# From token-major to slot-major dispatch in a mixture-of-experts layer: rows gathered by slot, outputs added and scattered back tile by tile

## The chip, the cores and the metric

One core of one Trainium2 chip. The metric is the device time of one execution in microseconds (us), the median over the runs; the kernel before has 825.24 (three runs, 820.98 to 825.40). One more execution was profiled: it took 828.35, of which 826.5 are the span from the first to the last instruction.

## The reference

`x` is 4 batches of 1024 tokens of 256 values in float32. The first half normalises `x`, multiplies it with a 256x256 matrix and adds one of 256 "patch" rows that a scan over the context has made; the result is added to `x` (called x1 here). The second half is a mixture of eight experts:

```python
logits = clip(xf @ Wr)                       # xf: normalised x1, 4096 tokens; 8 experts
top_v, top_i = top_k(logits, 2)
pos = rank of each (token, choice) within its expert, in token order
kept = pos < cap                             # cap = 1280 slots per expert
xe[expert, pos] = xf[token]                  # 8 x 1280 rows, empty slots zero
ye = (silu(xe @ W1) * (xe @ W3)) @ W2        # 256 -> 1024 -> 256
out[token] += weight * kept * ye[expert, pos]
return x1 + out
```

The weights of the two choices come from their two logits by a softmax. Everything counts in float32: each matmul of the experts is done as three, high x high, high x low and low x high, on values split into a high part (`float32r`) and the rest.

## The kernel before

It is written engine by engine, each with its own list of instructions and semaphores between them; nothing reorders them. A token is one row of one partition: batch b is 8 tiles (`j`) of 128 tokens.

**The way to the experts.** Per batch TensorE turns the normalised rows (`turn`), multiplies them and adds the patch rows (`attend`), turns the second normalisation and multiplies it with Wr (`route`). VectorE adds the residual, takes statistics, chooses two experts (`choose`) and, from counts that TensorE sums over the partitions (`offsets`), finds each token's slot (`place`). The batches overlap: in the round of batch b TensorE attends batch b and routes batch b - 1, and VectorE places batch b - 2. `place` writes the slot numbers `sidx`; POOL (GpSimd) then scatters the normalised rows into a table of 10240 slots in memory, 16 indirect DMAs of 128 rows a batch (L608 to L618). SP had filled that table with zeros early on (L468).

**The experts.** Expert e has ten tiles of 128 slots in three chunks: tiles 0 and 1, 2 to 5, and 6 to 9. Its count of tokens decides how many are worked on; the trace shows 9, 10, 7, 10, 7, 10, 6 and 7 tiles for experts 0 to 7. With seven tiles the second chunk has three (384 columns) and the third two (256); with six there is no third chunk. SP loads a chunk's rows (`load_rows`, L484), TensorE turns them (`turn_rows`, L987), ScalarE and VectorE split them (`high_rows`, `low_rows`). Then for each of eight blocks f of the hidden layer: 12 matmuls, silu on ScalarE (`sg`), product on VectorE (`hm`, L1406), high part on ScalarE (`act_h`, L788), low part on VectorE (`act_l`, L1396). TensorE may be two blocks ahead of `hm`. After the blocks come the y tiles, 24 matmuls each. ScalarE copies them out of PSUM (`ys`, L824) and stores them over the slots' rows (L828). The rows of the next chunk are turned between y tiles.

The weights of an expert come in six pieces of 128x1024. SP loads them into three buffers, POOL splits each into two halves of a weight buffer: `w_hi` (L584) and `w_lo` (L586). There are two weight buffers, so the pieces of expert e + 1 wait until expert e - 1 has done its last y tile (L580), and all six are then split in a row.

**The last stage.** When the experts' outputs are stored, POOL gathers them token by token into weight buffers that are no longer needed: first each token's lower slot (32 DMAs, L640), then, when those outputs are known to be there, the higher one (32 more, L648). VectorE adds them with their weights to x1 (`weigh`, L1373), and SP stores the result (L519). Which wait is right for the last batches is worked out from the counts (`shift`, `more`, `due`).

Of the kernel before, what the change touches and what calls it, by code (L numbers as in the profile page):

```python
# [27 lines left out]
P = 128  # L28
# [42 lines left out]
def depool_moe(nc, x, ctx_in, lens, w_in, b_in, g_res, g_init, w_r, w1, w3, w2, out):  # L71
# [16 lines left out]
    ZR = 4  # L88
    NZ = E * CAP // (P * ZR)
# [26 lines left out]
    def stores_of(c, filled):  # L116


        n = len(tiles_of(c, filled))
        pair = 1 if c == 1 and filled == LEAST or c == 2 and n == 2 else 2  # L120
        return [list(range(t, min(t + pair, n))) for t in range(0, n, pair)]
# [44 lines left out]
    slots = nc.dram_tensor("expert_slots", [E * CAP, D], F32).ap()  # L166

    ctx = ExitStack()
    with ctx:  # L169
# [7 lines left out]
        xs = sb("xs", [P, B * J, D])  # L177
# [3 lines left out]
        gidx = sb("gidx", [P, B, TOP_K, J], I32)  # L181
        wts = sb("wts", [P, TOP_K, B, J])
        swap = sb("swap", [P, B, J])
        more = sb("more", [P, 3, B])
        shift = sb("shift", [P, 3, 1])
        needs = sb("needs", [1, NC - 1], I32)
        ends = sb("ends", [P, 2, B])
        unmet = sb("unmet", [1, NC - 1, B - 1])
        unmet_sum = sb("unmet_sum", [1, NC - 1])
        due = sb("due", [P, 2, B], I32)  # L190
        counts = sb("counts", [1, E], I32)
        run = sb("run", [P, E])
        ed = sb("ed", [P, B, J])
        kept = sb("kept", [P, TOP_K, B, J])
# [31 lines left out]
        sidx = se("sidx", [P, B, TOP_K, J], I32)  # L226
        cx = se("cx", [P, 2, B, DG])
# [8 lines left out]
        zeros = se("zeros", [P, ZR * D])  # L236
# [46 lines left out]
        gslot = se("gslot", [P, TOP_K, J])  # L283
        early.close()
# [7 lines left out]
        rows = [sm(f"rows{c}", [P, n // P, D]) for c, (_, n) in enumerate(CHUNKS)]  # L292

# [5 lines left out]
        act_l = sm("act_l", [P, KF, 512], F32R)  # L299
        sg = [sm(f"sg{i}", [P, 512]) for i in range(2)]  # L300
        hm = [sm(f"hm{i}", [P, 512]) for i in range(2)]
        ys = [sm(f"ys{i}", [P, 2, D]) for i in range(2)]
        mid.close()


        def as_rows(w):
            return w[:].bitcast(F32).rearrange("p v k f -> p (v k f)" if len(w.shape) == 4 else "p k d -> p (k d)")\
                       .rearrange("p (t d) -> p t d", d=D)
        free13, free13l, free2, free2l = (as_rows(w) for w in (wh[0][0], wl[0][0], wh[0][1], wl[0][1]))


        low_at = [free13[:, 0:J], free13[:, J:2 * J], free13l[:, 0:J], free13l[:, J:2 * J]]
        high_at = [free2, free2l, free13[:, 0:J], free13[:, J:2 * J]]
# [8 lines left out]
        p_tot = ps[:, 2, 0:2 * E].rearrange("p (a e) -> p a e", a=2)  # L322

# [13 lines left out]
        zeros_set = sem("zeros_set")  # L337
        filled = sem("filled")
        scattered = [sem(f"scattered{b}") for b in range(B)]
        needs_ready = sem("needs_ready")  # L340
# [51 lines left out]
        sidx_ready = sem("sidx_ready")  # L392
# [13 lines left out]
        ys_ready = sem("ys_ready")  # L406
        stored = [sem(f"stored{i}") for i in range(2)]
        due_ready = sem("due_ready")
        low_in = [[sem(f"low_in{b}_{h}") for h in range(2)] for b in range(B)]
        high_in = [[sem(f"high_in{b}_{h}") for h in range(2 if b + 1 < B else J)] for b in range(B)]  # L410
        low_summed = sem("low_summed")
        summed = sem("summed")
        out_done = sem("out_done")

        SMALL = 5 * 16
        SCATTERED = 16 * TOP_K * J
# [3 lines left out]
        def stores(pairs, i):  # L420

            return (pairs + 1 - i) // 2
# [16 lines left out]
        def _(sp):  # L439
# [25 lines left out]
            for n in range(NSTAGE):  # L465
                load_piece(0, n, first=True)
            sp.wait_ge(zeros_set, 1)
            sp.dma_start(slots.rearrange("(n p r) d -> p n (r d)", p=P, r=ZR),  # L468
                         zeros[:, :].unsqueeze(1).to_broadcast([P, NZ, ZR * D])).then_inc(filled, 16)
# [3 lines left out]
            def wait_scatters(c):  # L473

                sp.wait_ge(scattered[0], SCATTERED)
                need = sp.value_load(needs[0:1, c:c + 1], min_val=1, max_val=B) if c < NC - 1 else B
                for b in range(1, B):
                    if c < NC - 1:
                        with sp.If(need > b):
                            sp.wait_ge(scattered[b], SCATTERED)  # L480
                    else:
                        sp.wait_ge(scattered[b], SCATTERED)

            def load_rows(e, c, again):  # L484
                c0, n = CHUNKS[c]
                if again:
                    sp.wait_ge(rows_in[c], 16 * e)
                    sp.wait_ge(xt_done[c], e)
                src = slots[bass.ds(e * CAP + c0, n), :].rearrange("(t p) d -> p t d", p=P)
                sp.dma_start(rows[c][:, :, :], src).then_inc(rows_in[c], 16)  # L490

            def expert_loads(e, more):

                load_rows(e, 1, True)
                if more:
                    load_rows(e + 1, 0, True)
                else:
                    sp.wait_ge(xt_done[0], E)
                    sp.dma_start(rows[0][:, :, :], slots[0:CHUNKS[0][1], :].rearrange("(t p) d -> p t d", p=P))\
                      .then_inc(rows_in[0], 16)  # L500
# [968 lines left out]
```

## Time and profile before

| | us |
|---|---|
| median of three runs | 825.24 |
| the profiled execution | 828.35 |
| its span | 826.5 |
| TensorE matmuls busy | 701.4 (85%) |
| VectorE busy | 390.2 (47%) |
| POOL busy | 319.6 (39%) |
| ScalarE busy | 277.6 (34%) |
| mean granted clock of TensorE | 0.935 of full |

Busy times are shares of the whole span and mix stages with different limits. The slices of the page are 20.7 us wide and tell the stages apart: the way to the experts fills slices 0 to 7, the experts 9 to 37. Rows of the timeline show the start, the duration, the engine, the line and the tiles; in square brackets stands how long the engine had been idle before and what released it. The end of a matmul is modelled, and spans on POOL are rough.

### The profile page before, as it was taken

The numbers are of one execution on the slowest core, as the hardware profiler recorded it, in microseconds if no ns is written. First come the engines' busy times: TensorE is split into PE (matmuls) and PEld (weight loads), VectorE is DVE, ScalarE is ACT, GpSimd is POOL, SyncE is SP. The second block draws the span as 40 slices with busy tenths as digits, with TensorE's granted clock in tenths as the row PEclk, the third lists the DMA queues.
The fourth block names the chain that finished last, engine by engine and source line by source line (L and its number), as shares of the span: only waits on it lengthen the run. The fifth ranks groups of instructions, "written<-read, shape, count | busy, mean of one in ns | idle before, by whom it ended". The sixth has DMA issues, their size and how long they took to land. (4 is left out here: it accounts for less than half of the span.)

```text
span 826.5 us, 12249 instructions
## 1 busy us (share of the span) xinstructions
PE 701.4 (85%) x4518; PEld 640.3 (77%) x4518; DVE 390.2 (47%) x859; ACT 277.6 (34%) x632; POOL 319.6 (39%) x252
## 2 busy tenths in 40 slices
PE   2797997629998899979989999899799989989900
PEld 1356886627998788979988999898789988889900
DVE  7859675613444442274263342534542353234652
ACT  3634662312332242234333332333233333234300
POOL 4515177766406300180081004504600081067784
PEclk9998996678999999999999999999999999999965
DMA  7960023327303130022231302231203021134355
GB/s 262 418 265 1 8 103 108 113 86 243 139 13 98 40 114 27 28 82 69 102 92 53 115 13 72 77 129 42 82 22 128 13 90 52 36 103 116 109 186 165
DMA packets 46706, 82.98 MB, mean 100 GB/s; under 512 B 5411, under 2 KB 33193, under 8 KB 45964
## 3 DMA queue, kind: packets, MB, share of 16 engines
q1 hardware_dynamic: 31372, 56.46, 19.6%
q0 software_dynamic: 6144, 16.62, 6.6%
q10 hardware_dynamic: 9088, 8.65, 3.1%
q8 instruction: 50, 0.82, 0.4%
q14 instruction: 52, 0.43, 0.2%
HBM read 50.16 MB, written 31.72 MB: 99 GB/s over the span
## 5 line engine op out<-in xcount | busy, mean ns | idle before, releaser
L1406 DVE TENSOR_TENSOR hm<-sg,ps 128x256 f32<-128x256 f32 (+3 forms) x184 | 97.6, 531 | 317.3 <-ACT sg L804 313.7
L584 POOL CAST w_hi<-stage 128x1024 fp32r<-128x1024 f32 x48 | 56.8, 1183 | 355.2 <-PE ps L1015 339.4
L1013 PE MATMUL ps<-xl_later,w_hi 128*128 128x512 f32 (+3 forms) x480 | 169.0, 352 | 0.1
L1015 PE MATMUL ps<-xh_later,w_lo 128*128 128x512 f32 (+3 forms) x480 | 168.3, 351 | 0.0
L1014 PE MATMUL ps<-xh_later,w_hi 128*128 128x512 f32 (+3 forms) x480 | 168.1, 350 | 0.0
L1013 PE MATMUL ps<-w_lo,act_h 128*128 128x256 f32 x528 | 153.7, 291 | 13.5 <-DVE act_l L1396 12.9
L804 ACT ACTIVATE sg<-ps 128x256 f32<-128x256 f32 (+3 forms) x184 | 86.6, 471 | 231.9 <-PE ps L1015 226.7
L1014 PE MATMUL ps<-w_hi,act_h 128*128 128x256 f32 x528 | 150.5, 285 | 0.0
L1015 PE MATMUL ps<-w_hi,act_l 128*128 128x256 f32 x528 | 150.3, 285 | 0.0
L1396 DVE TENSOR_TENSOR act_l<-hm,act_h 128x256 fp32r<-128x256 f32 (+3 forms) x184 | 144.0, 785 | 12.2 <-ACT act_h L788 8.6
L586 POOL TENSOR_TENSOR w_lo<-stage,w_hi 128x1024 fp32r<-128x1024 f32 x48 | 116.9, 2435 | 3.8
L1013 PEld LDWEIGHTS ps<-w_lo,act_h 128*128 128x128 f32 x528 | 102.9, 195 | 16.8 <-issue 15.5
L1014 PEld LDWEIGHTS ps<-w_hi,act_h 128*128 128x128 f32 x528 | 102.5, 194 | 0.1
L1015 PEld LDWEIGHTS ps<-w_hi,act_l 128*128 128x128 f32 x528 | 102.4, 194 | 0.0
L788 ACT ACTIVATE act_h<-hm 128x256 fp32r<-128x256 f32 (+3 forms) x184 | 92.0, 500 | 23.2 <-DVE hm L1406 20.3
L1015 PEld LDWEIGHTS ps<-xh_later,w_lo 128*128 128x128 f32 x480 | 90.3, 188 | 8.7
L1013 PEld LDWEIGHTS ps<-xl_later,w_hi 128*128 128x128 f32 x480 | 90.3, 188 | 8.4 <-issue 0.3
L1014 PEld LDWEIGHTS ps<-xh_later,w_hi 128*128 128x128 f32 x480 | 90.4, 188 | 8.2
L1013 PE MATMUL ps<-xl_first,w_hi 128*128 128x256 f32 x256 | 76.2, 298 | 17.1 <-DVE hm L1406 13.5
L615 POOL DMA_INDIRECT expert_slots<-hn,sidx x64 | 62.5, 976 | 42.7 <-ACT hn L709 23.5
L1014 PE MATMUL ps<-xh_first,w_hi 128*128 128x256 f32 x256 | 74.1, 289 | 2.3 <-issue 2.3
L824 ACT ACTIVATE ys<-ps 128x256 f32<-128x256 f32 x66 | 25.3, 384 | 147.2 <-PE ps L1015 144.9
(200 smaller groups left out, 852.3 us busy)
## 6 DMA issues: line engine op xcount, KB each, us to landing
stage<-in_L_ffn_W_dram SPq DMA_DIRECT2D x48, 512.0 KB, 4.8
expert_slots<-zeros SPq DMA_DIRECT2D x1, 10240.0 KB, 41.0
rows<-expert_slots SPq DMA_DIRECT2D x16, 512.0 KB, 4.0
expert_slots<-ys ACTq DMA_DIRECT2D x26, 256.0 KB, 2.3
xs<-in_x_dram SPq DMA_DIRECT2D x4, 1024.0 KB, 11.1
out_dram<-xs SPq DMA_DIRECT2D x11, 256.0 KB, 3.5
rows<-expert_slots SPq DMA_DIRECT2D x9, 256.0 KB, 2.8
expert_slots<-ys ACTq DMA_DIRECT2D x14, 128.0 KB, 1.9
```

The source lines that it names most:

```text
L584: pool.tensor_copy(hi, src).then_inc(w_hi, 1)
L586: pool.tensor_tensor(lo, src, hi.bitcast(F32), ALU.subtract).then_inc(w_ready, 1)
L615: pool.indirect_dma_start(slots, bass.IndirectOffsetOnAxis(ap=sidx[:, b, k, j:j + 1], axis=0), hn[:, b * J + j, :], None, bounds_check=E * ...
L788: act.activation(act_h[:, f, 0:n], hm[f % 2][:, 0:n], ACT.Copy).then_inc(ah_ready, 1)
L804: act.activation(sg[f % 2][:, 0:n], p_g[f % 2][:, 0:n], ACT.Silu).then_inc(sg_ready, 1)
L824: act.activation(ys[i][:, t - together[0], :], p_y[t % 2], ACT.Copy)\
L1013: pe.matmul(o, ah, bl, start=first, stop=False)
L1014: pe.matmul(o, ah, bh, start=False, stop=False)
L1015: return pe.matmul(o, al, bh, start=False, stop=last)
L1396: dve.tensor_tensor(act_l[:, f, 0:n], hm[f % 2][:, 0:n], act_h[:, f, 0:n].bitcast(F32), ALU.subtract).then_inc(al_ready, 1)
L1406: dve.tensor_tensor(hm[f % 2][:, 0:n], sg[f % 2][:, 0:n], p_u[f % 2][:, 0:n], ALU.mult)\
```

## The change

The order of work is turned from "where does each token go" to "which token is in each slot".

- After `place`, a slot number is split into a lane (its low 7 bits) and a tile (the rest). `lanes` makes a one-hot of the lane (128 x 16 x 128), `tokens` one of the tile times the token's number plus one (128 x 16 x 80). TensorE multiplies the two, 16 small matmuls a batch (`find_slots`), and the sum over batches (`found`) gives for each lane and tile the token plus one, or zero. From it come the row to read (an empty slot reads row 0) and the row to write (an empty slot's number lies out of bounds and is left out).
- SP stores x1 into the output, and the normalised rows into a table `normed_rows` of 4096 rows of 260 values, the last four of which carry the number of the first expert and both weights.
- POOL gathers the rows of a tile from that table (ten DMAs an expert), gathers the running sums from the output (ten), and after VectorE's add scatters them back (ten). The sums of an expert are gathered after all scatters of the one before have landed. Between these DMAs POOL splits the six weight pieces in four lots.
- VectorE finds the slots' weights (`weigh_rows`, three small operations a chunk) and adds y, weighted, from PSUM to the sums (`add`); ScalarE's copies and stores of y are gone.
- The zero fill, the scatter of rows, SP's row loads, the last gathers and sums, and SP's final stores are gone. At the end SP waits for all scatters.

```diff
+            def lanes(b):
+                ch.settle()
+                dve.tensor_tensor(lane_hot[:, :, :],
+                                  iota_s[:, 0:P].unsqueeze(1).to_broadcast([P, TOP_K * J, P]),
+                                  digit_f[:, 0, :].unsqueeze(2).to_broadcast([P, TOP_K * J, P]),
+                                  ALU.is_equal).then_inc(lane_hot_ready, 1)
+            def tokens(b):
+                ch.link(dve.tensor_tensor(tile_hot[:, :, :],
+                                          iota_s[:, 0:E * YT].unsqueeze(1).to_broadcast([P, TOP_K * J, E * YT]),
+                                          digit_f[:, 1, :].unsqueeze(2).to_broadcast([P, TOP_K * J, E * YT]),
+                                          ALU.is_equal))
+                dve.scalar_tensor_tensor(tile_tok[:, :, :],
+                                         token[:, :].unsqueeze(2).to_broadcast([P, TOP_K * J, E * YT]),
+                                         float(b * S), tile_hot[:, :, :], ALU.add, ALU.mult)\
+                   .then_inc(tile_tok_ready, 1)
...
+            def find_slots(b):
+                pe.wait_ge(lane_hot_ready, b + 1)
+                pe.wait_ge(tile_tok_ready, b + 1)
+                for k in range(TOP_K):
+                    for j in range(J):
+                        mm = pe.matmul(p_slot, lane_hot[:, k * J + j, :], tile_tok[:, k * J + j, :],
+                                       start=(k == j == 0), stop=(k + 1 == TOP_K and j + 1 == J))
+                mm.then_inc(slots_done, 1)
...
                     first(b, m)
                     if m == 0 and b >= 2:
                         offsets(b - 2)
+                    if m == PAIRS - 1 and b >= 2:
+                        find_slots(b - 2)
                     second(b - 1, m)
             offsets(B - 2)
             second(B - 1, 1)
             second(B - 1, 2)
+            find_slots(B - 2)
             second(B - 1, 3)
...
+            find_slots(B - 1)
             turn_rows(0, 0)
...
+            lanes(B - 2)
+            tokens(B - 2)
+            weights(0, B - 1)
+            found(B - 2)
 
             choose(B - 1)
             place(B - 1)
+            weights(B - 1, B)
+            lanes(B - 1)
+            tokens(B - 1)
+            found(B - 1)
+            dve.tensor_scalar(read_row[:, :], taken[:, :], 1.0, -1.0, ALU.max, ALU.add).then_inc(read_row_ready, 1)
...
+            pool.wait_ge(read_row_ready, 1)
+            pool.wait_ge(hn_stored, 16 * 2 * B)
+            gather_rows(0, 0)
+            gather_rows(0, 1)
+            pool.wait_ge(write_row_ready, 1)
+            for e in range(E):
+                if e:
+                    scatter_sums(e - 1, 2)
+                    splits(e + 1, range(0, 1))
+                gather_sums(e, 0)
+                gather_sums(e, 1)
+                if e + 1 < E:
+                    gather_rows(e + 1, 0)
+                gather_rows(e, 2)
+                if not e:
+                    splits(e + 1, range(0, 1))
+                splits(e + 1, range(1, 2))
+                scatter_sums(e, 0)
+                if e + 1 < E:
+                    gather_rows(e + 1, 1)
+                splits(e + 1, range(2, 4))
+                gather_sums(e, 2)
+                splits(e + 1, range(4, NPIECE))
+                scatter_sums(e, 1)
+            scatter_sums(E - 1, 2)
...
+                    def add(c, filled, tiles, t):
+                        tile = tiles[t]
+                        dve.wait_ge(y_done, YT * e + tile + 1)
+                        if t == 0:
+                            dve.wait_ge(sums_in[c], 16 * CHUNKS[c][1] // P * (e + 1))
+                            dve.wait_ge(weight_ready, 3 * (made_before(e, c) + 1))
+                        dve.scalar_tensor_tensor(sums[:, tile, :], p_y[t % 2], weight[:, tile:tile + 1],
+                                                 sums[:, tile, :], ALU.mult, ALU.add)\
+                           .then_inc(added, counted(c, filled, t))
```

`gather_sums(e, 0)` begins with `pool.wait_ge(scattered, 16 * YT * e)`; `scatter_sums` waits per tile for `added`, and `counted` lets the last tile that is worked on release all places behind it. In VectorE's `mlp` the adds stand after the last `act_l` of a chunk: in the first chunk `add` of tile 0, then `low_rows(e, 1)`, `weigh_rows(e, 1)` and the second add; in the second `low_rows(e, 2)`, `weigh_rows(e, 2)` and its adds. `weigh_rows(e + 1, 0)` stands in the second chunk, after `low_rows(e + 1, 0)`. TensorE's third and later y tiles wait for `added` where they waited for `ys_ready`.

## Rows read from the trace of the kernel before

**Rows 1.** The page's slices, busy tenths of TensorE in 40 equal slices.
```profile
PE   2797997629998899979989999899799989989900
```

**Rows 2.** Timeline of TensorE, 786 to 790: start us, us, engine, line, tiles.
```profile
786.85 0.28 PE L1015 MATMUL ps<-w_hi,act_l 128*128 128x256 f32 x1
```

**Rows 3.** Timeline of TensorE, 100 to 195, with idle before and its releaser.
```profile
108.20 1.06 PE L929 MATMUL ps<-wr,fT 128*128 128x8 f32 x8
...
136.10 1.95 PE L903 MATMUL ps<-ident,hn 128*128 128x128 f32 x8
...
142.94 3.42 PE L929 MATMUL ps<-wr,fT 128*128 128x8 f32 x16
...
150.58 1.09 PE L991 MATMUL ps<-ident,rows 128*128 128x128 f32 x4
154.04 0.55 PE L1013 MATMUL ps<-xl_first,w_hi 128*128 128x256 f32 x1 [2.37 <-issue]
...
187.92 1.97 PE L991 MATMUL ps<-ident,rows 128*128 128x128 f32 x8 [17.02 <-DMA rows<-expert_slots]
```

**Rows 4.** The page's groups, POOL: busy us, mean ns, then idle before.
```profile
L584 POOL CAST w_hi<-stage 128x1024 fp32r<-128x1024 f32 x48 | 56.8, 1183 | 355.2 <-PE ps L1015 339.4
...
L586 POOL TENSOR_TENSOR w_lo<-stage,w_hi 128x1024 fp32r<-128x1024 f32 x48 | 116.9, 2435 | 3.8
...
L615 POOL DMA_INDIRECT expert_slots<-hn,sidx x64 | 62.5, 976 | 42.7 <-ACT hn L709 23.5
```

**Rows 5.** Timeline of POOL in the last stage, 768 to 795.
```profile
768.75 2.08 POOL L632 DMA_INDIRECT w_hi<-expert_slots,gidx  x1 [0.30 <-issue]
...
787.85 7.21 POOL L632 DMA_INDIRECT w_lo<-expert_slots,gidx  x1 [0.31 <-issue]
```

**Rows 6.** Busy time by stretch, first chunks of experts 1 to 6; length, engines, clock.
```profile
253.70:274.20 20.50, 15.30 (x121) 14.48 (x120) 14.86 (x16) 6.46 (x17) 19.87 (x12) 1.00 0.29 84
...
sum 118.00, PE 91.84 PEld 87.22 DVE 80.90 ACT 37.65 POOL 113.26; mean PE 15.31 PEld 14.54 DVE 13.48 ACT 6.28 POOL 18.88
```

**Rows 7.** Timeline of TensorE in expert 0's first chunk, two matmuls 24 apart.
```profile
158.81 0.28 PE L1015 MATMUL ps<-xh_first,w_lo 128*128 128x256 f32 x1
...
161.64 0.28 PE L1015 MATMUL ps<-xh_first,w_lo 128*128 128x256 f32 x1
```

**Rows 8.** Timelines of VectorE and POOL in expert 1's first chunk.
```profile
258.42 0.42 DVE L1406 TENSOR_TENSOR hm<-sg,ps 128x256 f32<-128x256 f32 x1 [0.68 <-ACT sg L804]
258.75 2.63 DVE L1396 TENSOR_TENSOR act_l<-hm,act_h 128x256 fp32r<-128x256 f32 x1
...
258.71 2.39 POOL L586 TENSOR_TENSOR w_lo<-stage,w_hi 128x1024 fp32r<-128x1024 f32 x1
```

**Rows 9.** Groups by line and form, 192 to 216: expert 0's second chunk.
```profile
L1013 PE MATMUL ps<-xl_later,w_hi 128*128 128x512 f32 x32 | 12.6, 394 | 0.0
...
L1396 DVE TENSOR_TENSOR act_l<-hm,act_h 128x512 fp32r<-128x512 f32 x6 | 7.2, 1203 | 0.0
```

**Rows 10.** DMA issues: count, median us from issue to landing.
```profile
expert_slots<-hn,sidx POOLq DMA_INDIRECT x64, 2.4
```

**Rows 11.** The chain that ended last, near its end: start us, us.
```profile
814.63 4.23 DMA w_hi<-expert_slots,gidx
```

**Rows 12.** Timeline of VectorE on the way to the experts.
```profile
11.26 1.22 DVE L1111 TENSOR_TENSOR diag<-ident,bound 128x1024 f32<-128x1024 f32 x1
...
103.91 0.68 DVE L1212 TENSOR_TENSOR xs<-xs,ps 128x512 f32<-128x512 f32 x1
...
146.40 0.22 DVE L1231 TENSOR_SCALAR lg<-ps 128x64 f32<-128x64 f32 x1 [5.78 <-PE ps L929]
...
152.35 0.17 DVE L1268 TENSOR_TENSOR sidx<-gslot,over 128x16 int32<-128x16 f32 x1
```

**Rows 13.** Busy time by stretch, in TensorE's wait; the granted clock follows POOL's value.
```profile
184.50:187.90 3.40, 0.00 (x0) 0.00 (x0) 0.00 (x0) 0.00 (x0) 0.00 (x0) 0.50 0.79 234
```

**Rows 14.** Busy time by stretch: expert 4, seven tiles.
```profile
506.10:569.70 63.60, 61.05 (x473) 60.44 (x472) 27.82 (x54) 23.27 (x62) 21.44 (x13) 1.00 0.26 88
```

More of the change, by code:

```diff
@@ L114, in columns, with counted @@
         return max(turned(c, filled), 2 * P) if c + 1 == NC else len(tiles_of(c, filled)) * P
[L116 to L121, printed above, removed]
+    def counted(c, filled, t):
+        tiles = tiles_of(c, filled)
+        final = t + 1 == len(tiles) and c == (2 if filled > LEAST else 1)
+        return YT - tiles[t] if final else 1
     KINDS = [LEAST, LEAST + 2] + list(range(LEAST + 4, CAP // HALF_P + 1))
@@ L180, in depool_moe @@
         stage = [sb(f"stage{n}", [P, PW]) for n in range(NSTAGE)]
[L181 to L190, printed above, removed]
+        read_row = sb("read_row", [P, E * YT], I32)
+        write_row = sb("write_row", [P, E * YT], I32)
+        weight = sb("weight", [P, YT])
+        chosen = sb("chosen", [P, 2, max(n for _, n in CHUNKS) // P])
         counts = sb("counts", [1, E], I32)
         run = sb("run", [P, E])
-        ed = sb("ed", [P, B, J])
-        kept = sb("kept", [P, TOP_K, B, J])
         ident = sb("ident", [P, P])
@@ L484, in load_rows @@
[L484 to L500, printed above, removed]
-                load_rows(e, 2, True)
-                for n in range(NPIECE if more else 0):
-                    load_piece(e + 1, n)
@@ new lines, in store_extra @@
+            def store_extra(b):
+                dst = hn_rows[b * S:(b + 1) * S, D:D + EXTRA]
+                with nc.allow_non_contiguous_dma(reason="four words of each row"):
+                    sp.dma_start(dst.rearrange("(p j) d -> p j d", j=J), extra[:, b, :, :]).then_inc(hn_stored, 16)
+            for b in range(B):
+                store_x1(b)
+                store_hn(b)
+                if b + 2 == B:
+                    for n in range(NSTAGE):
+                        load_piece(1, n)
@@ L636, in _, with tiles_in @@
[L636 to L648 removed]
+            def tiles_in(c):
+                return range(CHUNKS[c][0] // P, sum(CHUNKS[c]) // P)
@@ new lines, in scatter_sums @@
+            def scatter_sums(e, c):
+                pool.wait_ge(sums_in[c], 16 * CHUNKS[c][1] // P * (e + 1))
+                for t in tiles_in(c):
+                    place = e * YT + t
+                    pool.wait_ge(added, place + 1)
+                    pool.indirect_dma_start(
+                        out_rows, bass.IndirectOffsetOnAxis(ap=write_row[:, place:place + 1], axis=0),
+                        sums[:, t, :], None, bounds_check=T - 1, oob_is_err=False).then_inc(scattered, 16)
@@ new lines, in splits @@
+            def splits(e, pieces):
+                if e < E:
+                    for n in pieces:
+                        split(e, n, e % 2, e >= 2)
+            pool.wait_ge(read_row_ready, 1)
[4 more added lines that the diff above has]
+            for e in range(E):
+                if e:
+                    scatter_sums(e - 1, 2)
[15 more added lines that the diff above has]
+                scatter_sums(e, 1)
@@ L1273, in place @@
-                ch.link(dve.tensor_tensor(run[:, :], run[:, :], p_tot[:, 1, :], ALU.add))
-                for i, e in enumerate((0, E - 1)):
-                    ch.step(dve.tensor_copy(ends[:, i, b:b + 1], run[:, e:e + 1]))
+                ch.link(dve.tensor_tensor(slot[:, :].rearrange("p (k j) -> p k j", k=TOP_K),
+                                          gslot[:, :, :], over[:, :, :], ALU.add))
+                ch.step(dve.tensor_scalar(digit[:, 0, :], slot[:, :], P - 1, None, ALU.bitwise_and))
@@ L1383, in _ @@
+            low_rows(0, 0)
+            weigh_rows(0, 0)
             for it in range(E // 2):
```

349 lines of the change are left out of this document (144 added, 205 removed).

## The prediction

> **What bounds the kernel now.** I read four views, the coarse one first. The page's slices show TensorE at nine tenths and more from slice 9 to slice 37, a gap at slice 8 and nothing in the last two [rows 1]: three stages with three limits.
>
> The timeline gives the two empty stretches their edges. TensorE's last matmul starts at 786.85 and takes 0.28 us [rows 2], and the span ends at 826.5: 39.4 us in which POOL gathers rows and VectorE sums them. At slice 8, TensorE stands for 17.02 us until 187.92 for rows of expert 0 [rows 3]; those loads wait for POOL's 64 scatters, 0.98 us each [rows 4] and 0.30 us apart, as the idle column of its timeline says [rows 5].
>
> In the expert loop I compared a stretch with its own work. The first chunk of experts 1 to 6 (gate and up on 256 columns, then one y tile: 96 + 24 matmuls) took 118.0 us in six [rows 6]. Unhindered, 24 such matmuls take 161.64 - 158.81 = 2.83 us, so 120 take 14.15 us and six chunks 84.9 us [rows 7]: 33.1 us are lost. The timeline says why: `act_l` (two operands in SBUF) takes 2.63 us where POOL's low part of a weight piece started just before it, while `hm` (one operand in PSUM) takes 0.42 us there [rows 8]. All six pieces of the next weights are split right there. Beside a chunk of 512 columns the same six splits stretch `act_l` to 1.20 us, and TensorE idles 0.0 us [rows 9].
>
> **The end.** The gathers and sums of the last stage go. After the last matmul there remain: VectorE's add of one y tile (0.42 us, as `hm`, which also reads one PSUM operand), then POOL's scatters. The last add releases places 6 to 9 of the last expert (it has seven tiles), so four scatters, 4 x (0.97 + 0.30) = 5.1 us, a landing of 2.4 us [rows 10], and SP's last wait, which I put at 0.3 us: 8.2 us in place of 39.4, so 31.2 less. Bounds: a spacing of 2.38 (the 2.08 us gather of [rows 5] and its 0.30) and a landing of 4.2 us (the longest on the chain, [rows 11]) make it 14.4, so 25 less; with 0.95 a scatter it is 32 less.
>
> **The way to expert 0.** Here the change adds work to a chain that was already the longest. Three terms:
> - Batch 0's slots are sought in the round of batch 2. After VectorE's residual at 103.9 [rows 12] (0.7 us) come `lanes` (2048 elements), some 1.7 us of stats and another residual, and `tokens` (twice 1280). The nearest row with two broadcast operands is 1.22 us for 1024 elements [rows 12], so 2.4 and 3.0 us. `tokens` is done at about 111.7; TensorE is through with its attention at 108.2 [rows 3] and then stands in `find_slots`, with the routing of batch 1 queued behind it. 16 matmuls at 0.12 us (the warm matmul of rows 7, 256 columns, so an upper estimate) end at 113.7: +5.5 us. For batch 1 the same comes while TensorE is still busy and VectorE waits for it: +0.3.
> - `find_slots` of batch 2 stands ahead of the last two routings. It waits for VectorE, which was through at 140.6 (146.40 - 5.78 [rows 12]) with three small operations that go; so 140.0, then 2.4 + 3.0 us, then 16 matmuls at the slow clock. The nearest rows are 0.24 us a transpose (1.95 for 8) and 0.21 a routing matmul [rows 3]: 3.8 us, so 149.2 where the routings had begun at 142.94 [rows 3]: +6.2.
> - Last batch: its logits, at 146.4 before [rows 12], come at 158.4. Slots were ready 6.1 us later (152.5 [rows 12]), so 164.5; digits and weights are eight small operations of 0.17, 1.3; `lanes` 2.4, `tokens` 3.0, `find_slots` 3.9, sum and read index two more, 0.4: 175.5. Two gathers 2.5, landing 3.0, and 3.5 us from the first transpose to the first matmul, as before (150.58 to 154.04 [rows 3]): 184.5 instead of 154.04.
>
> But the old kernel then stood at 170.9 for the second chunk's rows. The new one needs 16.9 us more (170.9 - 154.04), is at that place at 201.4 and finds its rows there, since POOL issued them at 183. So 201.4 against 187.9, +13.5. In that wait the granted clock was 0.50, the lower of its two levels, 1.2 GHz [rows 13]; a tile of 2.83 us that runs mostly at it costs some 2 us more (an estimate), which the new kernel does not pay there. Net **+11.5**. Bounds: `find_slots` free, and landing 2.4: +4. Its matmuls at twice these prices and a landing of 4.2: +22. The last batch's 1024 16-byte writes can start when its weights are there, about 166; `lanes` to `find_slots` hide nine microseconds of them, and what they took over that would be added.
>
> **The loop.** POOL's order now puts one split into an expert's first chunk and five behind it. 33.1 us over 36 splits is 0.92 us each. New: six splits in first chunks 5.5; two each in the 256-column third chunk of two experts 3.7; VectorE's new small weight operations behind a split 3; the first add of an expert waiting for its sums 3 in all. Together 16 instead of 33: **-17**. ScalarE loses its y copies and stores, which were not late; VectorE's 66 adds run while TensorE does the next tile. Bounds: only the first chunks pay, -28; all stalls stay and sums come late, +10. The zero fill goes too; the piece loads behind it on SP's queue wait for POOL's splits anyway.
>
> By the Trainium skill ("SBUF — State Buffer", Who interferes with whom) a VectorE instruction with two SBUF inputs and a GpSimd one that reads SBUF exclude each other for the whole instruction; the timeline agrees (2.63 against 0.42 us, [rows 8]). By that rule moving a split does not remove the block, and if no chunk absorbed it the -17 would be 0. The 512-column chunk absorbs it [rows 9], and the sum goes by that row.
>
> Sum: -31.2 + 11.5 - 17 = -36.7 against the profiled execution's 828.35 (span 826.5), so 791.7. That execution is 3.1 above the median of the runs, 825.24; from the median, **788.5**.
>
> **Rivals.**
> 1. The loop gives nothing: the stalls only move. For it: six splits remain, and `act_l` has two SBUF operands in every chunk. Against it: no idle in the 512-column chunk [rows 9]. Time: 825.24 - 31.2 + 11.5 = 805.5.
> 2. Sums come too late at a change of expert. The path is the last add 0.6 us after the old expert's end, four scatters 5.1, their landing or a split (3.6), two gathers 2.5, landing 3.0: 14.8 us, against an add due at 14.15 + 0.4. Behind the waiting add VectorE holds the second chunk's low rows, for which TensorE waits one tile later, so about 1 us is free. At 2.38 us a DMA and landings of 4.2 the path is 23.3 us: 7.7 too late for experts 3, 5 and 7, which follow one of six or seven tiles, and 1 to 3 for the others, which find one or two scatters left. That is 28 + 788.5 = 816.5. Against: the spacing was 1.27 in all of the 64 scatters.
> 3. Slower: POOL becomes the bound. It issues 240 indirect DMAs in the loop (30 an expert) and 42 splits of 3.65 us [rows 4], in order. At 1.27 a DMA that is 305 + 153 = 458 us in a loop of about 597 (from 184.5 to the matmuls' end, 787.1 + 11.5 - 17 = 781.6); an expert with seven tiles, 63.6 us now [rows 14], would need 60.0. It decides from (597 + 36.7 - 153) / 240 = 2.0 us a DMA. For it: gathers of 2.08 and 7.21 us beside VectorE's long run of sums [rows 5]. At 2.38 (2.08 + 0.30) POOL needs 724 us: 788.5 + 127 = 915. Against: the other gathers and all 64 scatters stayed near 0.97, and no such run of sums is left. The Trainium skill describes this starvation too ("SBUF — State Buffer", two separate sides: VectorE's two-port instructions keep GpSimd from writing descriptors, 620 ns becoming 3100). The timeline shows it for two gathers only [rows 5].
>
> **Numbers.** Forecast 0.70, rival 1 0.16, rival 2 0.06, rival 3 0.08. The forecast's own bounds (-32 + 4 - 28 and -25 + 22 + 10) are 769 and 832; all worst terms at once are unlikely. So faster by over 0.5% (4 us, about what a measurement here can tell) 0.87, within it 0.03, slower 0.10. The range 768 to 814 holds the forecast but for its worst corner, and rival 1.
>
> **What would show it.** TensorE's first `w_hi` matmul near 184, no wait for rows before the second chunk, and `find_slots` twice ahead of late routings; first chunks of experts 1 to 6 near 15 to 16 us; matmuls' end near 782 and about 8 us after it; POOL near 60% busy, indirect DMAs under 1.3 us apart. It is wrong if VectorE's add waits for sums, if TensorE waits for weights, or if POOL's spacing passes 1.5 us.

## The result, and the profile after

The changed kernel takes 791.3 us (median of four runs, 790.32 to 793.7) against 825.32 of the kernel before beside it: a ratio of 0.9601, interval 0.956 to 0.9642. The forecast was 788.5. The profiled executions are 790.32 (span 788.6) and 828.35 (span 826.5); cut at the same two places they compare as follows.

| stretch | before | after | difference | forecast |
|---|---|---|---|---|
| start to the second chunk's rows of expert 0 | 187.92 | 197.39 | +9.5 | +13.5 |
| from there to the last matmul's end | 599.2 | 579.6 | -19.7 | -19 (-17, and -2 for the clock) |
| from there to the span's end | 39.4 | 11.7 | -27.7 | -31.2 |
| span | 826.5 | 788.6 | -37.9 | -36.7 |

The sum is right within 1.2 us, but not its lines: two terms were 3.5 and 4 us off, in opposite directions, and the loop's is a sum of two misses. First the way to expert 0, on TensorE's timeline of the changed kernel (start us, us; in brackets the idle time before and what ended it).

```profile
108.47 2.20 PE L909 MATMUL ps<-tile_tok,lane_hot 128*128 128x80 f32 x16 [3.28 <-DVE tile_tok L1272]
110.47 3.56 PE L898 MATMUL ps<-wr,fT 128*128 128x8 f32 x16
...
140.90 0.19 PE L916 MATMUL ps<-tot,before 128*128 128x8 bf16 x1 [4.28 <-DVE tot L1230]
...
150.14 3.60 PE L909 MATMUL ps<-tile_tok,lane_hot 128*128 128x80 f32 x16 [2.12 <-DVE tile_tok L1272]
153.55 3.56 PE L898 MATMUL ps<-wr,fT 128*128 128x8 f32 x16
...
169.64 3.61 PE L909 MATMUL ps<-tile_tok,lane_hot 128*128 128x80 f32 x16 [8.27 <-DVE tile_tok L1272]
178.35 1.11 PE L973 MATMUL ps<-ident,rows 128*128 128x128 f32 x4 [5.10 <-DMA rows<-normed_rows,read_row]
180.77 0.55 PE L996 MATMUL ps<-xl_first,w_hi 128*128 128x256 f32 x1 [1.31 <-ACT xh_first L761]
197.39 1.04 PE L973 MATMUL ps<-ident,rows 128*128 128x128 f32 x8
```

L909 is `find_slots`, L898 a routing, L916 the sum of a batch's counts (`offsets`). Twice TensorE stands in front of the search (3.28 and 2.12 us) with a routing queued behind it, as foreseen; the last routings come at 153.55, which was 142.94 [rows 3]. At 197.39 nothing is waited for, where the kernel before waited 17.02 us.

The loop, by stretches: the first chunks of experts 1 to 6 (which [rows 6] shows for before), then everything from 197.39 to the last matmul's end; length, then busy time of TensorE, its weight loads, VectorE, ScalarE, POOL, the granted clock, the DMA share, GB/s.

```profile
265.01:281.04 16.03, 14.96 (x122) 14.54 (x121) 9.31 (x17) 5.74 (x16) 12.10 (x11) 1.00 0.29 90
...
sum 96.56, PE 88.89 PEld 86.26 DVE 51.80 ACT 34.68 POOL 73.00; mean PE 14.81 PEld 14.38 DVE 8.63 ACT 5.78 POOL 12.17
```
```profile
197.39:776.94 579.55, 561.89 (x3802) 526.31 (x3800) 286.60 (x530) 174.72 (x396) 372.36 (x302) 1.00 0.28 80
```

118.0 us became 96.56; at the rate of expert 0's steady matmuls they would be 84.9. The page's groups (busy us, mean ns; idle before, and what ended it) tell what did not happen:

```profile
L607 POOL DMA_INDIRECT out_dram<-sums,write_row x80 | 81.0, 1013 | 161.5 <-DVE sums L1401 147.0
L586 POOL DMA_INDIRECT rows<-normed_rows,read_row x80 | 79.2, 990 | 123.1 <-DVE read_row L1347 99.0
L596 POOL DMA_INDIRECT sums<-out_dram,write_row x80 | 84.2, 1052 | 25.5 <-issue 21.6
...
L1401 DVE SCALAR_TENSOR_TENSOR sums<-ps,weight,sums 128x256 f32<-128x256 f32 x66 | 31.8, 483 | 98.0 <-PE ps L998 97.4
```

VectorE's add (L1401) waited for y in 97.4 of its 98.0 us idle, hardly ever for sums; POOL's DMAs stayed near 1.0 us and POOL itself waited 147 us for those adds. So rivals 2 and 3 did not come about.

The end, on the timeline: the last matmul, the last add, the last four scatters.

```profile
776.66 0.28 PE L998 MATMUL ps<-w_hi,act_l 128*128 128x256 f32 x1
...
777.05 0.48 DVE L1401 SCALAR_TENSOR_TENSOR sums<-ps,weight,sums 128x256 f32<-128x256 f32 x1 [2.46 <-PE ps L998]
778.39 0.97 POOL L607 DMA_INDIRECT out_dram<-sums,write_row  x1 [2.03 <-DVE sums L1401]
...
782.22 0.97 POOL L607 DMA_INDIRECT out_dram<-sums,write_row  x1 [0.30 <-issue]
```

The add ends at 777.53, POOL begins 0.86 later, the four take 4.80, and 5.4 us lie between the last one's end and the span's.

### The profile page after: what moved, and what is told of

It is laid out like the page before. It is cut to its first block, busy times and chain, and to the rows that moved or that the text cites. A ratio compares the mean times of both kernels' runs of the same rounds, so it can differ in the third digit from the quotient of the medians.

```text
span 788.6 us, 12485 instructions
## 1 busy us (share of the span) xinstructions
PE 708.0 (90%) x4578; PEld 644.3 (82%) x4578; DVE 427.1 (54%) x922; ACT 251.5 (32%) x565; POOL 429.4 (54%) x366
## 4 chain that ended last, share of the span: by engine, by line
PE 74%; DVE 15%; issue 6%; ACT 2%; POOL 1%; DMA 1%; DVEq 0%; POOLq 0%; ACTq 0%
PE ps L996 21%; PE ps L998 20%; PE ps L997 20%; DVE act_l L1391 4%; PE ps L886 3%; PE ps L973 2%; DVE hm L1413 1%; PE ps L872 1%; PE ps L898 1%; PE ps L889 1%; ACT act_h L779 1%; ACT sg L788 1%; PE ps L909 1%; DVE st L1199 1%; DVE st L1151 1%
## 5 line engine op out<-in xcount | busy, mean ns | idle before, releaser
L607 POOL DMA_INDIRECT out_dram<-sums,write_row x80 | 81.0, 1013 | 161.5 <-DVE sums L1401 147.0
L996 PE MATMUL ps<-w_lo,act_h 128*128 128x256 f32 x528 | 151.5, 287 | 4.6 <-DVE act_l L1391 3.6
L997 PE MATMUL ps<-w_hi,act_h 128*128 128x256 f32 x528 | 148.9, 282 | 0.0
L586 POOL DMA_INDIRECT rows<-normed_rows,read_row x80 | 79.2, 990 | 123.1 <-DVE read_row L1347 99.0
L1391 DVE TENSOR_TENSOR act_l<-hm,act_h 128x256 fp32r<-128x256 f32 (+3 forms) x184 | 137.0, 746 | 12.5 <-ACT act_h L779 6.4
L996 PEld LDWEIGHTS ps<-w_lo,act_h 128*128 128x128 f32 x528 | 100.4, 190 | 7.4 <-issue 6.2
L997 PEld LDWEIGHTS ps<-w_hi,act_h 128*128 128x128 f32 x528 | 100.5, 190 | 0.1
L998 PEld LDWEIGHTS ps<-w_hi,act_l 128*128 128x128 f32 x528 | 100.4, 190 | 0.0
L596 POOL DMA_INDIRECT sums<-out_dram,write_row x80 | 84.2, 1052 | 25.5 <-issue 21.6
L779 ACT ACTIVATE act_h<-hm 128x256 fp32r<-128x256 f32 (+3 forms) x184 | 91.9, 500 | 14.5 <-DVE hm L1413 12.3
L1401 DVE SCALAR_TENSOR_TENSOR sums<-ps,weight,sums 128x256 f32<-128x256 f32 x66 | 31.8, 483 | 98.0 <-PE ps L998 97.4
## 6 DMA issues: line engine op xcount, KB each, us to landing
xs<-in_x_dram SPq DMA_DIRECT2D x4, 1024.0 KB, 11.7
```

The costliest lines, as they stand in the source:

```text
L586: pool.indirect_dma_start(rows[c][:, t - CHUNKS[c][0] // P, :], None, hn_rows, bass.IndirectOffsetOnAxis(ap=read_row[:, place:place + 1], ...
L596: pool.indirect_dma_start(sums[:, t, :], None, out_rows, bass.IndirectOffsetOnAxis(ap=write_row[:, place:place + 1], axis=0), bounds_check ...
L607: pool.indirect_dma_start(out_rows, bass.IndirectOffsetOnAxis(ap=write_row[:, place:place + 1], axis=0), sums[:, t, :], None, bounds_check ...
L779: act.activation(act_h[:, f, 0:n], hm[f % 2][:, 0:n], ACT.Copy).then_inc(ah_ready, 1)
L996: pe.matmul(o, ah, bl, start=first, stop=False)
L997: pe.matmul(o, ah, bh, start=False, stop=False)
```

## Experiments

My theory had three parts: the loop gains by where POOL's splits stand; the way to expert 0 loses by the order of search and routing; the end is a row of issues. The main rival was that the loop's gain comes from what went (the y copies, stores and row loads), with the stalls only moved. Loops below run from the second chunk's rows of expert 0 to the last matmul's end.

**splits_first**, from the changed kernel: from expert 1 on, the splits go back to the expert's start.

```diff
                 gather_sums(e, 0)
-                gather_sums(e, 1)
                 if e + 1 < E:
                     gather_rows(e + 1, 0)
+                if e:
+                    splits(e + 1, range(1, NPIECE))
+                gather_sums(e, 1)
...
+                if not e:
+                    splits(e + 1, range(1, 2))
```
(and likewise for the other splits behind it.)

> The changed kernel with one part undone: from expert 1 on, all six splits stand at the expert's start again (one behind the last scatters, five behind the first two sums and the next expert's first rows). Theory, the loop term: a split beside a chunk of 256 columns costs TensorE about 2 us, wherever the rows come from, so the first chunks of experts 1 to 6 go back from 96.6 us to between 112 and 118, and the time from 791.3 to 807 to 813. Rival: the loop's gain came from the y copies, the stores and the row loads that went, not from the order of the splits; then the first chunks stay near 97 and the time within 3 us of 791.

Measured: 811.13 us, ratio 0.9792 (0.9749 to 0.9835); loop 598.6, the old kernel's 599.2 again; the first chunks of experts 1 to 6 together:

```profile
sum 115.70, PE 92.77 PEld 87.48 DVE 78.06 ACT 34.75 POOL 96.53; mean PE 15.46 PEld 14.58 DVE 13.01 ACT 5.79 POOL 16.09
```

**before_spread**, the opposite, from the kernel before:

```diff
+                if again and n == 1:
+                    pool.wait_ge(y_done, YT * (e - 1) + 2)
```


> The kernel before with the loop part alone: from expert 2's weights on, the second to sixth split wait until the y tiles of the first chunk are done, so one split is left in a first chunk. Theory: the first chunks of experts 1 to 6 go from 118 us to about 97, the chunk of 512 columns absorbs the five, and the time goes from 825.3 to 803 to 808. Rival: the stalls only move to the next chunk, since its low part reads two operands in SBUF too; then the first chunks shrink but the time stays above 820.

Measured: 800.6 us, ratio 0.9658 (0.9607 to 0.971); loop 568.0, first chunks:

```profile
sum 90.13, PE 86.75 PEld 85.34 DVE 37.58 ACT 36.27 POOL 20.64; mean PE 14.46 PEld 14.22 DVE 6.26 ACT 6.05 POOL 3.44
```

Both say that the place of the splits is the loop's gain (but for the clock's 2 us), and nothing that the change removed. More than expected was in it: 31 us in the old kernel, where the changed one has 19.7. One split was left in each of these first chunks, and in five of the six it cost next to nothing (72.67 us in five, 14.53 each). The sixth, expert 5's, took 17.46: TensorE waited there for an `hm` whose silu began late, and why it did is not shown. The split's timeline in expert 2, and then that of the changed kernel, whose split comes behind the scatters:

```profile
345.63 2.42 POOL L588 TENSOR_TENSOR w_lo<-stage,w_hi 128x1024 fp32r<-128x1024 f32 x1
...
346.60 0.42 DVE L1408 TENSOR_TENSOR hm<-sg,ps 128x256 f32<-128x256 f32 x1 [11.66 <-ACT sg L806]
348.35 0.42 DVE L1398 TENSOR_TENSOR act_l<-hm,act_h 128x256 fp32r<-128x256 f32 x1
```
```profile
356.95 2.38 POOL L555 TENSOR_TENSOR w_lo<-stage,w_hi 128x1024 fp32r<-128x1024 f32 x1
...
357.11 2.51 DVE L1391 TENSOR_TENSOR act_l<-hm,act_h 128x256 fp32r<-128x256 f32 x1
...
360.20 0.38 PE L996 MATMUL ps<-xl_first,w_hi 128*128 128x256 f32 x1 [1.08 <-DVE hm L1413]
```

1.1 us into the chunk VectorE has no low part to make yet, and the split is over before the first (348.35). 3.6 us into it, it catches one for 2.51 us, `hm` behind it is late, and TensorE waits 1.08.

**routes_first**, from the changed kernel:

```diff
-            find_slots(B - 2)
             second(B - 1, 3)
+            find_slots(B - 2)
```
(and likewise in the rounds before; `found` moves into the next `choose`).

> The changed kernel with the slot search moved behind the routing it stood ahead of, for batches 0 and 2 (and 1), and VectorE's sum of the found slots moved into the next batch's choice. Theory: it is the order that cost 5.3 us in batch 2's round and about 6 ahead of the last routings, and not the search itself; the last batch's choice starts near 150 instead of 157, the first matmul of expert 0 near 172 instead of 180.8, and the time is 781 to 785 instead of 791.3. Rival: the rows are not there earlier because the stores of the normed rows or the clock set the start; then the first matmul stays above 178 and the time above 788.

Measured: 785.09 us, ratio 0.9492 (0.9449 to 0.9535), 9 us lower by the two ratios than the changed kernel. On its timeline batch 2's counts, the last routings and the first matmul of expert 0 (175.45, where near 172 was expected):

```profile
141.29 0.19 PE L916 MATMUL ps<-tot,before 128*128 128x8 bf16 x1 [3.86 <-DVE tot L1232]
...
148.22 3.42 PE L898 MATMUL ps<-wr,fT 128*128 128x8 f32 x16
151.50 3.61 PE L909 MATMUL ps<-tile_tok,lane_hot 128*128 128x80 f32 x16
...
175.45 0.55 PE L996 MATMUL ps<-xl_first,w_hi 128*128 128x256 f32 x1 [1.31 <-ACT xh_first L761]
```

The routings come 5.3 us earlier than in the changed kernel's profile, and still 5.3 later than in the kernel before (142.94). The places where TensorE sums a batch's counts say why. In the kernel before, batch 2's stand at 136.02:

```profile
136.02 0.19 PE L937 MATMUL ps<-tot,before 128*128 128x8 bf16 x1 [5.93 <-DVE tot L1248]
```

| us, between starts on TensorE | before | changed | routes_first |
|---|---|---|---|
| batch 0's counts to batch 1's (95.94; 92.84; 95.20) | 20.45 | 28.30 | 26.25 |
| batch 1's to batch 2's (116.39; 121.14; 121.45) | 19.63 | 19.76 | 19.84 |
| batch 2's to the last routings | 6.92 | 12.65 | 6.93 |

The order made the whole loss ahead of the last routings. In batch 0's search it made less: with the routing first, 5.8 of 7.9 us stay in these profiles. There batch 1's last routings are reached 14.63 us after the counts instead of 12.26, and the search behind them takes 3.39 us at a granted clock of 0.53. So with this order batch 2's search is hidden, and batch 0's is not.

**split0_later**, from the changed kernel: the first split too goes behind the gathers.

```diff
-                    splits(e + 1, range(0, 1))
...
-                if not e:
-                    splits(e + 1, range(0, 1))
-                splits(e + 1, range(1, 2))
+                splits(e + 1, range(0, 2))
```


> The changed kernel with the first split also moved out of the first chunk, behind the gathers of an expert. Theory: that one split makes nearly all of the 11.7 us still lost in the first chunks of experts 1 to 6 (96.6 against 84.9 us unhindered); they come down to 86 to 90, the later chunks absorb it, and the time is 782 to 785. Rival: what is left in the first chunks comes from the descriptors of the scatters and gathers that POOL writes there; then they stay above 94 and the time within 2 us of 791. Second rival: POOL comes late with the weights of short experts, and TensorE waits for them at an expert change.

Measured: 797.49 us, ratio 0.9638 (0.9595 to 0.968): slower, if anything. The first chunks fell to 90.75, as expected, but the loop is 582.1. TensorE's waits name the place (us in all, times, the longest): the y matmuls wait for low parts.

```profile
PE ps L993 <- DVE act_l L1388: 13.9, 12, 2.2
```

In the changed kernel that was 3.6 us in six, the longest 1.74. Ten of the twelve waits here are in the loop (11.3 us). The other two are in expert 0:

```profile
195.99 4.45 DVE L1388 TENSOR_TENSOR act_l<-hm,act_h 128x256 fp32r<-128x256 f32 x2
...
197.74 2.42 POOL L555 TENSOR_TENSOR w_lo<-stage,w_hi 128x1024 fp32r<-128x1024 f32 x1
```
```profile
198.09 0.35 PE L993 MATMUL ps<-w_lo,act_h 128*128 128x256 f32 x1 [0.77 <-DVE act_l L1388]
...
200.58 0.55 PE L993 MATMUL ps<-w_lo,act_h 128*128 128x256 f32 x1 [1.91 <-DVE act_l L1388]
```

The splits met the last two low parts of a chunk, for which the y matmuls wait with nothing else to do: 2.7 us (0.77 and 1.91). This edit leaves expert 0's order as it was, and the changed kernel's first chunk there took 16.62 us, this one 20.87. In this execution the granted clock was still 0.62 from 185 to 187, where the changed kernel's was 1.00 from 185.2, so the low parts came later and met a split that they had just missed there. So my second theory: a split's price goes by its place within a chunk.

**four_splits**: splits 0 to 3 in one run behind the gathers.

```diff
-                    splits(e + 1, range(0, 1))
...
-                splits(e + 1, range(1, 2))
+                if not e:
+                    pool.wait_ge(y_done, 1)
+                splits(e + 1, range(0, 4))
...
-                splits(e + 1, range(2, 4))
```

> The changed kernel with the first four splits in one run behind the gathers, so that they begin when a first chunk's y tiles are at hand (in expert 0 held until its first y tile is done), and none beside the last low parts of the second chunk. Theory, the price of a split goes by its place in a chunk: beside the last low part before the y tiles it is 2 to 4 us, since nothing is left to do, beside the gate and up matmuls of a chunk of 384 or 512 columns nothing. Then the first chunks of experts 1 to 6 stay near 90, TensorE's waits for act_l at the y tiles (13.9 us in 12 with the split moved alone) fall below 5, and the time is 5 to 7 below the changed kernel: ratio 0.951 to 0.954. Rival: what is saved in one place is paid in another, because POOL has 61 us of work for experts of 57 to 65 us; then the ratio stays at 0.959 or above.

Measured: 794.52 us, ratio 0.965 (0.9605 to 0.9696), loop 579.6: the rival's figure. The waits for `act_l` fell to 2.9 us as the theory said, but those for `hm` rose to 12.1 (4.3 with the split moved alone, 10.5 in the changed kernel), and VectorE's timeline in expert 2 shows a thing that I had priced too low:

```profile
390.61 2.32 DVE L1371 TENSOR_TENSOR weight<-chosen 128x2 f32<-128x2 f32 x1
392.84 0.54 DVE L1411 TENSOR_TENSOR hm<-sg,ps 128x384 f32<-128x384 f32 x1
```

An add of two columns (0.16 us alone) stood 2.32 us beside a split, with the 384-column chunk's `hm` behind it, for which TensorE waited 2.74.

**dense** takes these small operations away (one weight an expert in each row, copied by ScalarE).

```diff
-    EXTRA = 4
+    EXTRA = E
...
+                act.activation(weight[:, first:first + n], rows[c][:, :, D + e], ACT.Copy).then_inc(weight_ready, 1)
```

> The changed kernel with VectorE's three small weight operations a chunk gone: a row of the normed rows carries one weight for each of the eight experts (8 words in place of 4), and ScalarE copies the column of the expert. Theory: these operations read two operands in SBUF and stand up to 2.3 us behind a split of POOL (mean 0.89 us where 0.16 is their length alone), and VectorE's next work late with them; without them the expert loop is 2 to 5 us shorter and the ratio 0.954 to 0.958. Rival: they stood where VectorE had time, and ScalarE's copies or the longer stores cost as much; then the ratio stays at 0.960.

Measured: 792.55 us, ratio 0.961 (0.957 to 0.9651), loop 578.8: no gain, the rival: in the changed kernel's order these operations stand where VectorE has time.

**order_only**: routes_first, with the splits held by waits and one more wait of POOL at the start (that of routes_ge, below).

```diff
+                pool.wait_ge(y_done, YT * e + 1)
+                splits(e + 1, range(0, 3))
                 gather_rows(e, 2)
                 scatter_sums(e, 0)
+                pool.wait_ge(y_done, YT * e + 3)
+                splits(e + 1, range(3, NPIECE))
+                gather_sums(e, 2)
                 if e + 1 < E:
                     gather_rows(e + 1, 1)
...
```


> The changed kernel with the routings ahead of the slot searches, POOL's products behind the first comparisons, and the splits held by waits: three behind a first chunk's first y tile, three behind the second chunk's first y tile, so that none stands beside the low parts of a 256-column first chunk or ahead of a chunk's y tiles. The small weight operations stay. Theory: a split costs nothing where the kernel before with its splits spread had none of it (its loop took 568.0 us, the changed kernel's 579.6), so the loop is 570 to 575 us and the ratio 0.937 to 0.943. Rival: POOL's share decides, the loop stays near 579 and the ratio at 0.949 to 0.953; second rival: TensorE waits for the third chunk's rows, which are now gathered behind three splits, in the experts with seven tiles.

Measured: 783.2 us, ratio 0.9516 (0.9468 to 0.9564), loop 577.7. But one wait of TensorE makes 11.2 of it:

```profile
PE ps L995 <- DVE xl_later L1356: 11.2, 1, 11.2
```

It is in expert 7, and it is rival 2 of the prediction: VectorE's first add waits 14.2 us for sums, and behind it stand the second chunk's low rows. Expert 6 has six tiles, the shortest, and the held splits made POOL late. Without it the loop is 566.5, below what was expected. **combined**, the same with dense:

> Both: the new order of order_only and the weights of dense. Theory: the small weight operations are what is left beside the splits in the second chunk, so the loop comes to 567 to 571 us, the last matmul ends near 745, and the ratio is 0.930 to 0.937. Rival: with one of the two in place the other gives nothing, and the ratio is that of the better of the two.

Measured: 780.99 us, ratio 0.9469 (0.9428 to 0.951), loop 576.5 with the same 11.2. The intervals overlap: what dense adds stays open.

**order_last**: the two gathers that stood behind the late splits go ahead of them, into POOL's idle time.

```diff
+                gather_sums(e, 2)
+                if e + 1 < E:
+                    gather_rows(e + 1, 1)
                 pool.wait_ge(y_done, YT * e + 3)
                 splits(e + 1, range(3, NPIECE))
-                gather_sums(e, 2)
```


> The order of order_only with two things exchanged: the third chunk's sums and the next expert's second rows are gathered ahead of the last three splits, in the 6 to 10 us in which POOL stood waiting there, and not behind them. Theory: TensorE's one wait of 11.2 us in expert 7 (VectorE's first add of the expert waits for sums that POOL gathers late, after an expert of six tiles) falls to 0 to 2 us, nothing else moves, the loop is 567 to 570 us in place of 577.7, and the ratio is 0.937 to 0.942. Rival: the later splits now stand beside the 256 columns of the third chunk in the two experts of seven tiles and cost there what is saved; then the loop stays above 574 and the ratio at 0.948 or above.

Measured: 771.89 us, ratio 0.9345 (0.9304 to 0.9385), lower than expected and below both kernels. Its stretches, first chunks and loop:

```profile
sum 90.10, PE 87.48 PEld 85.91 DVE 40.25 ACT 34.16 POOL 53.18; mean PE 14.58 PEld 14.32 DVE 6.71 ACT 5.69 POOL 8.86
```
```profile
190.80:758.07 567.27, 558.38 (x3802) 525.68 (x3800) 270.85 (x530) 174.13 (x396) 370.40 (x306) 1.00 0.29 82
```

The wait of 11.2 is 0.7. POOL is busy as long as before (370 us); only its order and its waits are others, and the loop is 12.3 us shorter than the changed kernel's.

**no_empty**, for the end, leaves out the last scatters of expert 7's places 7 to 9, which hold no token in these inputs:

```diff
+                    if e == E - 1 and t > 6:
+                        continue
```

> The changed kernel without the scatters of the last expert's places 7 to 9, which hold no token in these inputs (so it would leave results out for other inputs). Theory: the end is POOL's row of issues, 1.28 us each, and a constant behind the last one; from the matmuls' end to the span's end 11.7 us become 7.8, and the ratio falls by 0.0047. Rival: the landing of the last scatter that carries rows sets the end, and the three empty ones were hidden beside it; then the tail stays above 11 and the ratio at 0.960.

Measured: 787.53 us, ratio 0.9585 (0.9531 to 0.9639), too wide to tell. The trace tells: the last matmul ends at 776.59, the one scatter left starts at 778.03, and the span ends at 784.1. The tail is 7.5, so the three empty scatters were on the path, and 5.1 us follow the last one whatever it carries.

**before_ge_first** and **routes_ge** are about the start, where the changed kernel's profile was some 3 us ahead before its first slot search began (routes_ge is routes_first with the same line).

```diff
+            pool.wait_ge(ge_ready, 2)
             for a in range(2):
                 pool.tensor_tensor(wcx[:, a, :, :], cx[:, a, :, 0:D],
```

> The kernel before with one wait more: POOL's two products of the context wait for VectorE's first two comparisons, which read one operand in SBUF and took 5.32 us beside them (1.41 us for a later pair alone). Theory: the two exclude each other, so the pair takes 1.4 to 2.8 us, TensorE's first depooling matmul comes at 21.5 to 22.5 instead of 24.8, and the time falls by about 2.5 us where TensorE's clock rises no later. Rival: POOL's products become the late one, since they start 1.7 us later; then the first depooling matmul stays at 24.5 or later.

> The changed kernel with the routings ahead of the slot searches, and POOL's products held behind VectorE's first comparisons. Theory: the gains of both add: first matmul of expert 0 near 172.5 (175.45 with the routings alone, whose first comparisons took 5.71 us), ratio 0.945 to 0.947. Rival: TensorE's clock, which rises at its own time in this stretch, takes the gain back; then the first matmul stays near 175 and the ratio near 0.949.

Measured: before_ge_first 824.6 us, ratio 0.9999 (0.996 to 1.0037); routes_ge 784.5, ratio 0.9533 (0.949 to 0.9577). VectorE's pair of comparisons in the kernel before, and with the wait:

```profile
13.47 5.32 DVE L1130 TENSOR_SCALAR ge<-iota_s,bound 128x1024 bf16<-128x1024 f32 x2
```
```profile
13.30 1.41 DVE L1131 TENSOR_SCALAR ge<-iota_s,bound 128x1024 bf16<-128x1024 f32 x2
```

The pair is short and TensorE's first matmul behind POOL's products comes at 22.77 instead of 24.80, but the time does not show it. In routes_ge it comes at 22.91, in routes_first at 25.16: 2.25 us ahead. The lead is still 2.3 us at 76.22 (78.55 in routes_first), 1.6 at 82.08 (83.68), and 0.6 at batch 1's counts (120.85 against 121.45) and at expert 0's first matmul. It shrinks where the granted clock is the lower one of the two: 0.60 against 0.69 between the first two of these places (5.86 and 5.13 us), and 0.50 against 1.00 in batch 1's last routings (3.59 and 2.53). So in this pair the clock took most of the gain back, as the rival said.

## Why the prediction came out

The sum is partly luck: its terms missed in both directions.

**The loop, -17.** The mechanism is shown both ways (splits_first, before_spread), so rival 1 is out. The clock's -2 is measured too: from the second chunk's rows to the start of that tile's last matmul 5.77 us before, 3.60 after, so -2.2. The sizes were off. The four terms add up to 15.2 and not to 16, and eight of slices 9 to 37 stand at 7 or 8 tenths and not at nine [rows 1]. More than that, the step that put all 33.1 us down to splits failed: first chunks without any split take 90.10 to 90.75 (order_last, split0_later, four_splits) and not 84.9, so over 5 us of the 33.1 stay whatever the splits do. In order_last part of it is TensorE's short waits for `hm`; the rest is not explained. The six splits left in first chunks cost 5.8 to 6.5 (96.56 less those), near the 5.5 said. Against the missing 5, splits in third chunks, small weight operations and late sums were put at 9.7 together, and what the later chunks lost comes to 3.9 (-19.7, less the clock's -2.2, less the first chunks' -21.4). Of those the sums cost nothing, and the small operations nearly nothing (dense). The misses cancel: that -17 came out so near is luck, the mechanism is not.

**The way, +13.5 to the second chunk.** 9.5 in this pair of profiles. Each execution varies here: with the way unchanged TensorE came to that place at 187.92 and 191.99 (before, before_spread), and at 197.39, 198.71, 201.57, 201.36 and 201.48 (after, no_empty, splits_first, split0_later, four_splits); the means differ by 10.1. The order was the cause of the price of batch 2's search, as said (6.2 said, 5.7 measured), and not of most of that of batch 0's (routes_first). Batch 0's search, put at 5.5, cost 7.9. Its wait and its matmuls were 5.3 (105.19 to 110.47), as said. What was left out is the clock behind the wait: the granted clock was 0.50 in the routing after it and 0.56 from there to batch 1's counts (1.00 and 0.71 before), and these took 3.42 and 7.25 us instead of 2.37 and 5.82, 2.5 more. Together the searches delayed the last routings by 13.7 us where 12.0 was said; they come only 10.6 later, since this execution was 3.1 us early at batch 0's counts, which is luck. The chain behind them was too dear: from the last batch's logits to the first matmul 26.1 was said and 23.55 measured (157.22 to 180.77), above all because rows are there 4.3 us after the first gather begins (174.05 to 178.35) and not 5.5, and the first matmul follows in 2.4 and not 3.5.

**The end, -31.2.** Mis-sized by 3.5: the landing and SP's wait were put at 2.7 and are 5.4 (5.1 in no_empty), and POOL starts 0.86 after the add. The four scatters, 5.1, are 4.8.

**Its signs.** First `w_hi` matmul 180.77 (near 184 said), matmuls' end 776.94 (782), the tail 11.7 (8), first chunks 15.5 to 16.9 (15 to 16), POOL busy 54% (60), spacing 1.3. Rival 2's price was real: order_only paid it once, as 11.2 us. Rival 3's place was not reached. By the Trainium skill ("SBUF — State Buffer", two separate sides) descriptors starve beside two-port instructions; no DMA of the loop shows it (means 0.99 to 1.05 us in the groups above). That it made the two long gathers of the kernel before [rows 5] was not shown either: other gathers beside the same run of VectorE's sums took 0.95 to 1.22 us.

## What to carry to other kernels

Price work that blocks another engine by what that engine has to do at the moment: the same split cost next to nothing at the start of a chunk, about 1.1 us some way into it and up to 2.7 ahead of its y tiles. Before you divide a stretch's loss among pieces of work, take the pieces out and see what loss stays. An engine that is busy half the time can still set the pace by its order alone; hold long pieces with a wait on the consumer's progress, and put what is needed next ahead of that wait. Small matmuls whose result is not needed yet (here the slot search) belong behind the work that feeds the next decision, not in front of it.

## What the runs showed of the hardware

- A one-operand comparison is blocked too: 5.32 us for the pair beside POOL's products, 3.52 in the changed kernel's profile where POOL began 0.34 us after it, 1.41 alone. By the Trainium skill ("SBUF — State Buffer", Who interferes with whom) `tensor_scalar` can take both ports, and whoever issues first has them for the whole instruction; the three values fit that. Which of them an execution gets depends on when a load lands: POOL's products begin when `b_row` is there, at 13.12 in the first and 13.79 in the second.
- Being short is no protection: an add of 128x2 took 2.32 us beside a split (0.16 alone).
- Empty scatters, all of whose rows are out of bounds, take the same 0.97 us and 0.30 between as full ones, and about 5 us pass from the last one's end to the span's end.
